# Experts' gate split on upper halves, copies of z in two parts, position products moved, and the start of the first routed block rearranged

### Which function is being tuned?

```python
# mixture of experts, on normed tokens z
probs = softmax(z @ router_w + router_b)
top_p, top_i = top_k(probs, 2);  top_p = top_p / sum(top_p)
out = sum_k top_p[k] * (z @ expert_w[top_i[k]] + expert_b[top_i[k]])

# squared attention, 4 heads, on normed tokens
q, k, v = silu(x @ Wq + bq), silu(x @ Wk + bk), silu(x @ Wv + bv)
pos_attn  = einsum("nm,bmd->bnd", rel, v)          # rel[n, m] = pos_w[S - 1 + m - n]
scores    = where(causal, (q @ k.T / sqrt(hd)) ** 2, 0)
self_attn = silu(scores) @ v
out = relu(u * layernorm([self_attn, pos_attn]) @ Wf + bf) + x

# routed blocks: 33 steps, each chooses one of 19 operations from its own state
op = argmax(h[0, 0, :19])
if attn_mask[step, op]: h = softmax(h wq[op] (h wk[op]).T / sqrt(32)) (h wv[op]) wo[op]
if ffn_mask[step, op]:  h = relu(h @ w1[op] + b1[op]) @ w2[op] + b2[op]
```

### What does the change do?

Six edits. (1) Each gate is kept in f32, the bf16 parts are the upper halves of the f32 words (`gupper` lies on the same bytes as `gparts`), and the multiplication with the share writes the first part at once. (2) The copies of z are made in two halves of the columns, the first as soon as half of z is normed, each with its own semaphore. (3) The position product of the next group is made in two steps behind the third and fourth pair of values of the present group. (4) On TensorE the first routed block has the same branches as the others, with the feed-forward first. (5) The two fillers ahead of it stand before the reading of the state, and three more behind it. (6) The first choice of an operation comes after the second normed chunk instead of the first.

```diff
--- before.py
+++ after.py
@@ -153,7 +153,7 @@
                 o = by_quarter(ch(outs[i], k))
                 dve.tensor_tensor(o, o, ps[:, 4 * half:4 * half + 4, at:at + 2 * NQ].rearrange("p q (g n) -> p g q n", g=2),
                                   ALU.mult).then_inc(scaled, 1)
-            if first and k == 0:
+            if first and k == BANKS_FREE - 1:
                 first()
 
     def run_act(act):
@@ -1104,7 +1104,7 @@
     differences = sem("me_differences")
     exp_done = sem("me_exp_done")
     parts_made = sem("me_parts_made")
-    repeated = sem("me_repeated")
+    repeated = [sem(f"me_repeated_{half}") for half in range(2)]
     gt_ready = sem("me_gt_ready")
     gt_copied = sem("me_gt_copied")
     gate_ready = sem("me_gate_ready")
@@ -1141,10 +1141,10 @@
 
             def turn_gates(half):
 
-                pe.wait_ge(parts_made, 3 * half + 4)
+                pe.wait_ge(parts_made, 2 * half + 3)
                 for t in range(8 * half, 8 * half + 8):
                     mm = pe.transpose(turned_gates(half)[:, t % 8 * 128:(t % 8 + 1) * 128],
-                                      m.gparts[:, t, :, :].rearrange("p a e -> p (a e)"), m.identb[:, :])
+                                      m.gupper[:, t, :, :, 1].rearrange("p a e -> p (a e)"), m.identb[:, :])
                 mm.then_inc(gt_ready, 1)
 
             def gate(w):
@@ -1183,10 +1183,13 @@
         @block.sync
         def _(sp):
 
-            sp.wait_ge(norm.done, NCH)
-            for j in range(J):
-                for e in range(4):
-                    sp.dma_start(m.zrep[32 * e:32 * e + 32, j, :], z[32 * j:32 * j + 32, :]).then_inc(repeated, 16)
+            for half in range(2):
+                part = slice(half * COLS // 2, (half + 1) * COLS // 2)
+                sp.wait_ge(norm.done, NCH // 2 * (half + 1))
+                for j in range(J):
+                    for e in range(4):
+                        sp.dma_start(m.zrep[32 * e:32 * e + 32, j, part], z[32 * j:32 * j + 32, part])\
+                            .then_inc(repeated[half], 16)
 
         def add(dve, k):
             c = slice(k * CH, (k + 1) * CH)
@@ -1236,24 +1239,24 @@
                 step(dve.tensor_tensor(sel, sel, lots(m.elg, half), ALU.mult))
                 step(dve.tensor_reduce(place, sel, AXX, ALU.add))
                 step(dve.reciprocal(share, place))
-                step(dve.tensor_tensor(sel, sel, over(share), ALU.mult))
 
                 tiles = slice(8 * half, 8 * half + 8)
-                g4 = m.sel2[:, :].rearrange("p (t e) -> p t e", t=G * S)[:, tiles]
-                r4 = m.key[:, :].rearrange("p (t e) -> p t e", t=G * S)[:, tiles]
-                dve.tensor_copy(m.gparts[:, tiles, 0, :], g4).then_inc(parts_made, 1)
-                dve.wait_ge(parts_made, 3 * half + 2)
-                step(dve.tensor_tensor(r4, g4, m.gparts[:, tiles, 0, :], ALU.subtract))
-                dve.tensor_copy(m.gparts[:, tiles, 1, :], r4).then_inc(parts_made, 1)
-                dve.wait_ge(parts_made, 3 * half + 3)
-                step(dve.tensor_tensor(r4, r4, m.gparts[:, tiles, 1, :], ALU.subtract))
-                dve.tensor_copy(m.gparts[:, tiles, 2, :], r4).then_inc(parts_made, 1)
+                step(dve.tensor_tensor(m.gparts[:, tiles, 0, :].rearrange("p t (j e) -> p t j e", j=J),
+                                       sel.rearrange("p (t j) e -> p t j e", j=J),
+                                       share.rearrange("p (t j) -> p t j", j=J).unsqueeze(3)
+                                       .broadcast_to([128, G * S // 2, J, E]), ALU.mult))
+                dve.tensor_tensor(m.gparts[:, tiles, 1, :], m.gparts[:, tiles, 0, :], m.gupper[:, tiles, 0, :, 1],
+                                  ALU.subtract).then_inc(parts_made, 1)
+                dve.wait_ge(parts_made, 2 * half + 2)
+                dve.tensor_tensor(m.gparts[:, tiles, 2, :], m.gparts[:, tiles, 1, :], m.gupper[:, tiles, 1, :, 1],
+                                  ALU.subtract).then_inc(parts_made, 1)
 
             for half in range(2):
                 choose_experts(half)
-            dve.wait_ge(repeated, 16 * J * 4)
             for w in range(NW):
                 k, grp, j = steps_of[w]
+                if w % (NW // 2) == 0:
+                    dve.wait_ge(repeated[w // (NW // 2)], 16 * J * 4)
                 dve.wait_ge(gate_ready, w + 1)
                 if w >= GZ and w % J == 0:
                     dve.wait_ge(out_ready, (w - GZ) // J + 1)
@@ -1358,11 +1361,13 @@
                         if s == S - 1:
                             mm.then_inc(scores_ready, 1)
 
-            def position(g):
-                pe.wait_ge(v_done, g // 2 + 1)
-                for s in range(S):
-                    pe.matmul(ps[:, 6 + g % 2, N:2 * N], vtok[:, (2 * g + s) * 128:(2 * g + s + 1) * 128],
-                              m.relt[:, s, :], start=(s == 0), stop=(s == S - 1))
+            def position(g, s):
+                if s == 0:
+                    pe.wait_ge(v_done, g // 2 + 1)
+                    if g >= 2:
+                        pe.wait_ge(pv_copied, g - 1)
+                pe.matmul(ps[:, 6 + g % 2, N:2 * N], vtok[:, (2 * g + s) * 128:(2 * g + s + 1) * 128],
+                          m.relt[:, s, :], start=(s == 0), stop=(s == S - 1))
 
             def values(u0):
 
@@ -1370,9 +1375,8 @@
                 if u0 % UG == 0:
                     if g == 0:
                         pe.wait_ge(v_biased, NCH)
-                    if g >= 2:
-                        pe.wait_ge(pv_copied, g - 1)
-                    position(g)
+                        for s in range(S):
+                            position(0, s)
                     pe.wait_ge(v_spread, AH if g < 2 else 2 * AH)
                 pe.wait_ge(act_done, u0 // 2 + 1)
                 for s in range(S):
@@ -1385,6 +1389,8 @@
                                            start=(h == 0 and s == 0), stop=(h == AH - 1 and s == S - 1))
                             if k == 1 and s == S - 1:
                                 mm.then_inc(pv_ready, 1)
+                if g + 1 < G and u0 % UG >= UG - 2 * S:
+                    position(g + 1, u0 % UG // 2 - S)
 
             for u in range(0, NU + LAG, 2):
                 if u < NU:
@@ -1914,32 +1920,23 @@
                     pe.sem_inc(sg["z2_copied"], NCH)
                     next_matrices()
 
-                if leading:
-                    with pe.If(pe.snap(regs[2]) > 1):
-                        attention()
-                    with pe.Else():
-                        without_attention()
+                with pe.If(pe.snap(regs[2]) < 2):
+                    without_attention()
+                    feed_forward()
+                with pe.Else():
+                    attention()
                     with pe.If(pe.snap(regs[2]) < 3):
                         feed_forward()
                     with pe.Else():
                         without_feed_forward()
-                else:
-                    with pe.If(pe.snap(regs[2]) < 2):
-                        without_attention()
-                        feed_forward()
-                    with pe.Else():
-                        attention()
-                        with pe.If(pe.snap(regs[2]) < 3):
-                            feed_forward()
-                        with pe.Else():
-                            without_feed_forward()
 
             gate.pe(pe)
             pe.sem_inc(sets[1]["z2_copied"], NCH)
+            pe.wait_ge(gate.done, BANKS_FREE)
+            keep_busy(pe, m, 0, 2)
             state(pe, "pe", regs, 0)
             with pe.If(running(pe, regs)):
-                pe.wait_ge(gate.done, BANKS_FREE)
-                keep_busy(pe, m, 0, 2)
+                keep_busy(pe, m, 0, 3)
                 pe.wait_ge(gate.done, NCH)
                 body(0, True)
                 in_turns(pe, regs, body, PE_TURNS, 1)
@@ -2314,7 +2311,8 @@
     m.key = view(at, "", [nl]); at += nl
     m.one1 = view(at, "", [nl]); at += nl
     m.sel2 = view(at, "", [nl]); at += nl
-    m.gparts = view(at, "", [G * S, 4, 32], BF16); at += G * S * 64
+    m.gparts = view(at, "", [G * S, 4, 32])
+    m.gupper = view(at, "", [G * S, 4, 32, 2], BF16); at += G * S * 128
     m.stat = view(at, "", [4, G * S * J]); at += 4 * G * S * J
     m.gt = view(at, "", [COLS], BF16); at += COLS // 2
     m.gz = view(2 * r, "", [8, CH])
```

### What does the profiler show before the change?

How to read it: one execution, slowest core, us unless ns; L and a number is a source line. 1 busy time by engine, 2 the same in 40 slices (tenths; PEclk the granted TensorE clock), 3 DMA queues, 4 the chain that set the end, 5 groups by cost and what they waited for, 6 DMA issues and landing times. The chain is left out here.

```text
span 605.7 us, 15495 instructions
## 1 busy us (share of the span) xinstructions
PE 517.7 (85%) x6315; PEld 298.3 (49%) x6320; DVE 411.9 (68%) x772; ACT 304.4 (50%) x526; POOL 158.9 (26%) x210
## 2 busy tenths in 40 slices
PE   7967779998887969887888888789999999999983
PEld 3546544466655622355555544425553654365320
DVE  5568977675454879687888749736766675758453
ACT  4155535234352210359888844345566555655553
POOL 0106413000000000404656500001770285048300
PEclk9587999999999798897999989859999999999978
DMA  7400006000000580000000000000000000000002
GB/s 248 46 1 3 4 18 212 2 1 2 1 2 1 103 176 1 2 1 1 3 1 2 3 18 1 8 13 2 1 3 12 1 2 1 12 1 2 1 7 74
DMA packets 21796, 15.09 MB, mean 25 GB/s; under 512 B 17209, under 2 KB 20313, under 8 KB 21082
## 3 DMA queue, kind: packets, MB, share of 16 engines
q1 hardware_dynamic: 21722, 14.00, 9.5%
HBM read 8.71 MB, written 1.08 MB: 16 GB/s over the span
## 5 line engine op out<-in xcount | busy, mean ns | idle before, releaser
L1978 ACT ACTIVATE R<-ps 128x512 f32<-128x512 f32 x96 | 52.1, 594 | 41.3 <-PE ps L1711 41.3
L2154 DVE TENSOR_REDUCE R<-ps 128x4 f32<-128x1024 f32 x48 | 56.5, 1208 | 10.2 <-PE ps L1697 9.9
L1490 POOL TENSOR_TENSOR R<-R 128x512 f32<-128x512 f32 x32 | 45.3, 1417 | 46.4 <-DVE R L1424 46.4
L2062 POOL TENSOR_TENSOR R<-R 128x512 f32<-128x512 f32 x42 | 53.3, 1269 | 15.7 <-ACT R L1978 15.7
L1424 DVE TENSOR_TENSOR R<-ps,lasting 128x512 f32<-128x512 f32 x64 | 41.2, 686 | 12.6 <-PE ps L1356 12.6
L1711 PE MATMUL ps<-tmpA,R 32*128 32x256 f32 x384 | 49.2, 374 | 0.0
L1697 PE MATMUL ps<-R,tmpA 32*128 32x256 f32 x384 | 47.7, 400 | 0.0
L1457 ACT ACTIVATE R<-R 128x1536 f32<-128x1536 f32 x32 | 47.2, 1477 | 0.1
L1356 PE MATMUL ps<-R,Q 32*128 32x128 f32 (+1 forms) x512 | 31.4, 359 | 14.2 <-ACT R L1473 14.2
L1711 PEld LDWEIGHTS ps<-tmpA,R 32*128 32x128 f32 x384 | 36.3, 185 | 1.0
L1356 PEld LDWEIGHTS ps<-R,Q 32*128 32x128 f32 x512 | 25.4, 192 | 21.7 <-DVE R L1424 18.4
(11 more groups left out here) (325 smaller groups left out, 1101.1 us busy)
## 6 DMA issues: line engine op xcount, KB each, us to landing
R<-z SPq DMA_DIRECT2D x16, 256.0 KB, 5.0
R<-in_qv SPq DMA_DIRECT2D x1, 2560.0 KB
x<-in_x SPq DMA_DIRECT2D x4, 256.0 KB, 3.8
out<-x SPq DMA_DIRECT2D x4, 256.0 KB, 3.0
lasting<-in_lasting SPq DMA_DIRECT2D x1, 811.0 KB, 8.6
early<-in_early SPq DMA_DIRECT2D x1, 793.5 KB, 7.6
scatter<-in_scatter SPq DMA_DIRECT2D x1, 512.0 KB, 6.1
P<-scratch_w SPq DMA_DIRECT2D x16, 32.0 KB, 2.5
```

Of the source, the lines that this page charges most:

```text
L1490: pool.tensor_tensor(diagonal(u), diagonal(u), diagonal(u), ALU.mult).then_inc(diag_squared[1], 1)
L1978: act.activation(m.et[:, g % 2, j, :], ps[:, turned_bank(g, j), :], ACT.Exp)\
L2062: pool.tensor_tensor(m.esum[:, g % 2, two, :], m.et[:, g % 2, two, 0:N], m.et[:, g % 2, two, N:2 * N], ALU.add).then_inc(sg["halves_added" ...
L2154: dve.tensor_reduce(m.parts[:, g % 2, :, a:a + 2, 3 * g].rearrange("p s i -> p i s"), ps[:, a:a + 2, :].rearrange("p i (s m) -> p i s m", ...
```

### What were the times without the change?

| | |
|---|---|
| median of 3 runs | 608.83 us (606.17 to 614.88) |
| profiled execution, its own time | 607.85 us |
| its span | 605.7 us |
| PE busy | 517.7 us (85%) |
| DVE busy | 411.9 us (68%) |
| ACT busy | 304.4 us (50%) |
| DMA in 208 to 212, 212 to 216, 216 to 220 us | share 1.07, 0.97, 1.00; 217, 217, 209 GB/s |
| one half of the experts' split with the share multiplied in (three operations of 0.42, three of 0.29 us) | 211.56 to 213.80 us |
| PE busy and granted clock, 384 to 388 us | 3.10 us, 1.00 |
| PE busy and granted clock, 388 to 390, 390 to 392 us | 0.00 us, 0.70; 1.70 us, 0.50 |
| granted clock, 392 to 404, 404 to 408, 408 to 412 us | 0.50, 0.77, 1.00 |
| first routed block (feed-forward only) on PE | 396.2 to 411.0 us |
| feed-forward of a later block | 457.4 to 467.9 us, clock 1.00 |

### Did it help?

New time over old: 0.989, so faster.

| | before | after |
|---|---|---|
| median, first measurement (4 runs each) | 611.21 us | 601.69 us (600.73 to 606.16) |
| ratio, 95% interval | | 0.989 (0.985 to 0.994) |
| median, measured again (13 and 4 runs) | 610.33 us | 603.51 us, ratio 0.987 (0.977 to 0.997) |
| profiled execution, its own time | 607.85 us | 602.02 us |
| its span | 605.7 us | 600.0 us |

The kernel became 1.1% faster. That is some 6 us, where the prediction summed 10.2. The ratio compares fast runs alone and is the figure to go by; the two medians of four runs lie 9.5 us apart. Executions of one kernel scatter by several microseconds, together with the clock granted to TensorE: in 19 runs of the kernel before, three at a mean granted clock of 0.94 took 602.4 to 602.7 us and one at 0.912 took 615.3 us. So small parts are read from stretches of the traces and not from whole times.

A forecast was written before the change was run, and what follows sets the result against it. The prediction took waits at three places, all on the path, as the bound: experts -3.8, squared attention -2.9, first routed block -3.5 us. Together -10.2 us from a base near 608.3 us gave 598.1 us, predicted as 598, range 593 to 604.

The forecast's parts named there:

- Experts: At the gating: copies of z in halves and a shorter split start it near 221.7 instead of 225.56 us, about -3.8 us.
- my rival: Experts: each copy costs 1.17 us whatever its size, second half of gating starts 8 us late, kernel takes 611 us.
- First routed block: TensorE at this block: fillers from about 388 us and code in line, start 1.5 us earlier, 2 us less: -3.5 us.
- nothing later is waiting for anything else: Whole kernel: all three places lie on the path, so their gains sum to -10.2 us.
- Squared attention: TensorE's pairs: half a position product gives 2.18 us, inside the pitch; seven stops of 0.51 us go, 0.4 each: -2.9 us.

### Why was the prediction wrong in its size?

The prediction said 598 us in a range of 593 to 604, by a sum of three gains: 3.8 us in the experts, 2.9 us in the squared attention and 3.5 us at the first routed block. The measured median of 601.69 us lies in the range, but the gain, 1.1% (0.6% to 1.5%), is half of the 2.2% that 598 us would have been against the 611.21 us measured beside it (1.7% from the prediction's own base of 608.3 us). The main cause of the measured gain is the experts' stage. With its two edits alone the kernel took 602.88 us against 609.02, a ratio of 0.993 (0.988 to 0.997). The edits at the first routed block alone gave 1.000, and the moved position products alone have a single execution, so their gain is known from the trace only.

**Experts: right.** I said that VectorE waited 2.20 us for the copies of z, that bytes and not their number held these, and that copies in halves with a shorter split bring the first gated product 3.8 us earlier. It came 4.25 us earlier (24.60 to 20.35 us from the normed z). Thirty-two copies of 128 KB were issued over 20.82 us, sixteen of 256 KB over 18.77 us, so halving a copy nearly halved its time: my rival, in which each copy keeps its 1.17 us, is refuted. The split needs the earlier copies: with the split alone VectorE waited 4.18 us for the copies and the first product came at 24.63 us, as before. The copies in halves alone were not run.

**First routed block: wrong, and the largest miss.** I said that with fillers from about 388 us "and the code in line" the block would start 1.5 us earlier and take 2 us less, and that "nothing later is waiting for anything else". The step that failed is this last one: the sum put the jump over the attention's code at nothing once the feed-forward stood first. Up to the end of the feed-forward the gain was even larger than I had counted: it ended 20.2 us behind the norm's last spread instead of 25.4, since it started 2.0 us earlier and ran at full clock. Then nearly all of it was given back. In the kernel before, TensorE's 2.15 us wait in front of the block had held the last 1.0 us of one branch, 3.6 us long, that jumps over the attention's code, and 1.1 us of semaphore and branch instructions behind it. With the feed-forward first in the code, the same jump comes behind it: 3.3 us in the changed kernel (402.2 to 405.5 us), for which TensorE stood 3.00 us, and 4.3 us with a wait of 3.94 us where these edits were alone. The clock then fell to half and the second block's first four matmuls took 3.31 us, against 1.96 us where no wait stood before them. From the last spread to the steady part of the second block it was 43.11 us before and 42.43, 45.38, 43.12 and 43.45 us in the four traces with the new order: no gain on the whole. With the three edits of this place alone the ratio was 1.000 (0.998 to 1.002), not the 0.994 that 3.5 us would be.

With only the old order put back into the changed kernel, the jump (3.8 us) was again in front and no wait behind. This stretch took 43.23 us, but the kernel as a whole was at 0.998 (0.994 to 1.002) of before, not at the changed kernel's 0.989. The stretch explains 0.8 us of these 5. Of the rest, its one profile shows a loop branch of 2.65 us in a later block, with a wait of 2.17 us, and more time at half clock elsewhere; whether the order brings these about stays open.

That code which is skipped costs such a jump fits the Trainium skill, page "Runtime: NRT & Kernel Launch", section "Instruction fetch mechanics": a taken branch to a target outside the loaded window has to fetch the page before the engine goes on. The traces here agree. The jump over the attention took 3.3 to 4.5 us, twice in each of the nine traces, against 0.24 us in the median of the changed kernel's line, and each of these eighteen jumps has a transfer of 16 KB on a DMA queue of the kind "instruction" within it: from 392.40 to 393.58 us in the kernel before, where the branch ran from 391.46 to 395.09. The branches of 0.5 to 0.9 us have none. That the branch waits for just this transfer is inferred from the times. The same skill, page "Advanced Engine Details and Errata", section "Control Flow Timing", gives about 108 ns for a compare and branch; the long ones here are thirty to forty times that, and the measurement decides.

**Squared attention: the mechanism was right, the size was not.** I said that a whole position product stops the loop for 0.51 us in each of seven groups and that half a product fits within the pitch of 2.21 us, for 2.9 us in all. From the first to the last of 27 pairs in a row, which takes in six such stops, the gain was 0.95 us (60.60 to 59.65), where 0.4 us a stop would be 2.4. One term was too small and one was put at nothing. Half a product makes the pair 2.28 us, not 2.18: two matmuls alone took 0.70 us and not half of the 1.13 us of four. Above the pitch of 2.21 that is 0.07 us, twice a group. And VectorE's copy of a finished group out of PSUM, 0.68 us, had run in the shadow of the stop. Without the stop it delays the next pair to 2.39 us. With these copies left out that pair takes 2.21 us and the 27 pairs 58.56 us, so the copies took back 1.1 us.

**The clock.** I counted on clock only at the first block. In the nine profiled executions the unchanged start up to the experts took 201.0 to 206.1 us, with 30.7 to 51.2 us of it at half clock. Between the before and the after trace it grew by 3.8 us, and the last block was 2.7 us shorter. Of the last block, it stays open why it took about 20 us in both profiles of the changed kernel and 22.5 to 23.3 us in all seven others, among them one of the changed kernel with only the copies left out; that one speaks for chance.

### What carries over to other kernels?

When an engine waits on its sequencer at a branch, look up that branch's own duration first. Here reordering the code moved a long jump, and only the 1.1 us of it that lay under the end of the feed-forward was hidden. Before a stop on one engine is removed, list what the others do in its shadow, because that work becomes the next wait. Where two things must both be there, here the gates and the copies they are multiplied with, shortening the one that ends first gives nothing.

### What did the runs show of the hardware?

A compare and branch of TensorE's sequencer took 3.3 to 4.5 us where it skipped the attention's code, against 0.24 us in the median of the same line in the changed kernel, and a 16 KB transfer of the kind "instruction" ran within each such branch. Five fillers (4.8 us of matmul work) ahead of such a wait of 2.69 us did not keep the clock: with the old order put back it was half for 10 us of the feed-forward. With the new order, and two waits of at most 0.85 us in that place, the clock stayed full through the feed-forward in three of four traces. In the fourth TensorE had no wait there, and yet the clock was half for 3.4 us within the feed-forward, so the waits alone do not settle it. SBUF to SBUF copies of 256 KB and of 128 KB, one behind the other, moved at about the same rate: 4 MB were issued over 18.77 us and 20.82 us.
